# Last-row terms of an inverse transform on four row groups, and the output in seven transfers

## What was changed

The last row is copied four times, to the partitions 0, 32, 64 and 96, each copy with the chunks m and m + 4 alone (32 elements of 4 channels instead of all). The last-row terms are made in two groups, for the chunks 0 to 3 and 4 to 7, each with 32 matmuls: for each tile of the output four matmuls, from four row groups into four banks. They always start the sum of a bank, and the row products of `dsel` end it. So row products now have four banks, and column products four. The order of the groups on TensorE changes with it, the warm-up matmuls before the first group are three instead of four behind it, and ScalarE takes `final_copy(3)` before `z_copy(5)`. The output goes in seven transfers instead of six. Further up, `g_high(1, 1)` stands before `residual(1, 0)` on ScalarE, and `biases(0)` stands behind `copy_ga(0, 1)` on VectorE.

```diff
--- before.py
+++ after.py
@@ -139,7 +139,7 @@
         n_room = norm[:].rearrange("p g m -> p (g m)")
         n_d = C * LP
         dsel = n_room[:, 0:n_d].rearrange("p (o l) -> p o l", o=C)
-        last = wx[0:LP + QB].rearrange("p v b k n -> p (v b k n)")[:, 0:n_d].rearrange("p (o l) -> p o l", o=C)
+        last = wx[0:3 * LP + QB].rearrange("p v b k n -> p (v b k n)")[:, 0:n_d].rearrange("p (o l) -> p o l", o=C)
 
         u_room = u[:].rearrange("p v i j q -> p (v i j q)")
         warm_room = t_hl[:, 0, 0:512]
@@ -175,8 +175,8 @@
             return u_banks[s][v][:, 0:2 * KJ * K1].rearrange("p (h j i) -> p i j h", h=2, j=KJ)
 
         last_ps = fw[1]
-        zr_ps = bank[5:8]
-        zc_ps = bank[0:5]
+        zr_ps = [*bank[5:8], bank[0]]
+        zc_ps = bank[1:5]
 
         def const(name, rows=P):
             a, b = F32_CONSTS[name]
@@ -260,7 +260,7 @@
 
         LE = (0, 4, 8, 12, 15, K1)
         FINAL_POOL = tuple(S * k for k in range(3, ZCH - 2))
-        OUT = ((0, 2), (2, 4), (4, 5), (5, 6), (6, 7), (7, ZCH))
+        OUT = ((0, 2), *((k, k + 1) for k in range(2, ZCH)))
 
         def store_out(eng, a, b):
 
@@ -328,7 +328,8 @@
             store_x2(1)
             reload_x2(1)
             store_out(sp, 0, 2)
-            store_out(sp, 2, 4)
+            store_out(sp, 2, 3)
+            store_out(sp, 3, 4)
             store_out(sp, 4, 5)
             store_out(sp, 5, 6)
             store_out(sp, 6, 7)
@@ -529,9 +530,9 @@
                 act.wait_ge(zeroed, ALL_CLEARED)
                 for t in (0, 1):
                     n = len(range(t, K1, 4))
-                    ps = last_ps[C * t:C * t + QB, 0:C * n].rearrange("p (l o) -> p o l", l=n)
-                    nc.scalar.copy(last[0:QB, :, t:K1:4], ps)
-                    ins = nc.scalar.copy(last[LP:LP + QB, :, t:K1:4], ps)
+                    for m in range(4):
+                        ps = last_ps[C * t:C * t + QB, 0:C * n].rearrange("p (l h m o) -> p m h o l", l=n, h=2, m=4)
+                        ins = nc.scalar.copy(last[LP * m:LP * m + QB].rearrange("p (h m o) l -> p m h o l", h=2, m=4)[:, m, :, :, t:K1:4], ps[:, m])
                 ins.then_inc(last_scalar, 1)
 
             def d_start(a):
@@ -544,13 +545,13 @@
 
             def z_copy(k):
                 act.wait_ge(i1_ps, k + 1)
-                nc.scalar.copy(z[:, 2 * k:2 * k + 2], zr_ps[k % 3][:, 0:2 * S * W].rearrange("p (o n) -> p o n", o=2)).then_inc(z_done, 1)
+                nc.scalar.copy(z[:, 2 * k:2 * k + 2], zr_ps[k % 4][:, 0:2 * S * W].rearrange("p (o n) -> p o n", o=2)).then_inc(z_done, 1)
 
             def final_copy(k):
 
                 act.wait_ge(i2_ps, S * k + 1)
                 n = FINAL_POOL.index(S * k)
-                ps = zc_ps[S * k % 5][0:H, 0:4 * W]
+                ps = zc_ps[S * k % 4][0:H, 0:4 * W]
                 nc.scalar.copy(out_copies[:, n].rearrange("n (s o m) -> n s o m", s=S, o=2),
                                ps.rearrange("n (o s m) -> n s o m", o=2, s=S)).then_inc(out_copy, 1)
 
@@ -577,8 +578,8 @@
             relu(4, 0)
             g_high(1, 0)
             normalise(1, 1)
+            g_high(1, 1)
             residual(1, 0)
-            g_high(1, 1)
             residual(1, 1)
             relu(0, 1)
             relu(1, 1)
@@ -628,8 +629,8 @@
             z_copy(2)
             z_copy(3)
             z_copy(4)
+            final_copy(3)
             z_copy(5)
-            final_copy(3)
             final_copy(4)
             z_copy(6)
             final_copy(5)
@@ -838,9 +839,9 @@
                 dve.wait_ge(zeroed, ALL_CLEARED)
                 for t in (2, 3):
                     n = len(range(t, K1, 4))
-                    ps = last_ps[C * t:C * t + QB, 0:C * n].rearrange("p (l o) -> p o l", l=n)
-                    nc.vector.tensor_copy(last[0:QB, :, t:K1:4], ps)
-                    ins = nc.vector.tensor_copy(last[LP:LP + QB, :, t:K1:4], ps)
+                    for m in range(4):
+                        ps = last_ps[C * t:C * t + QB, 0:C * n].rearrange("p (l h m o) -> p m h o l", l=n, h=2, m=4)
+                        ins = nc.vector.tensor_copy(last[LP * m:LP * m + QB].rearrange("p (h m o) l -> p m h o l", h=2, m=4)[:, m, :, :, t:K1:4], ps[:, m])
                 ins.then_inc(last_vector, 1)
 
             def d_select(a):
@@ -861,7 +862,7 @@
                 n = 2 * k + q
                 dve.wait_ge(i2_ps, n + 1)
                 dst = res_parts[:, q, :, 2 * W * k:2 * W * (k + 1)].rearrange("n s (o m) -> n s o m", o=2)
-                ps = zc_ps[n % 5][0:H, 0:4 * W].rearrange("n (o s m) -> n s o m", o=2, s=S)
+                ps = zc_ps[n % 4][0:H, 0:4 * W].rearrange("n (o s m) -> n s o m", o=2, s=S)
                 nc.vector.tensor_tensor(dst, ps, dst, ALU.add).then_inc(out_done, 1)
 
 
@@ -885,10 +886,10 @@
             g_low(0, 0)
             copy_ga(0, 0)
             weights_high(0, 0)
-            biases(0)
             weights_low(0, 0)
             g_low(0, 1)
             copy_ga(0, 1)
+            biases(0)
             copy_ga(0, 2)
             prep_stats(1)
             copy_ga(0, 3)
@@ -1165,46 +1166,41 @@
 
             def back_product(m, o, q, l, waves, rhs, **edge):
                 at = 64 * q + LP * l
-                return nc.tensor.matmul(zr_ps[m % 3][at:at + LP, S * W * o:S * W * (o + 1)], waves[:, 4 * m + 2 * o + q], rhs[:, l], **edge)
+                return nc.tensor.matmul(zr_ps[m % 4][at:at + LP, S * W * o:S * W * (o + 1)], waves[:, 4 * m + 2 * o + q], rhs[:, l], **edge)
 
             def last_back(k):
                 if k == 0:
                     pe.wait_ge(back_ld, 16)
                     pe.wait_ge(last_scalar, 1)
                     pe.wait_ge(last_vector, 1)
+                    pe.wait_ge(d_selected, 1)
                 else:
-                    pe.wait_ge(z_done, k - 1)
+                    pe.wait_ge(z_done, k)
                 for o, q, l in BACK_TILES:
-                    for m in (k, k + 1):
+                    for m in range(k, k + 4):
                         at = slice(LP * (m - k), LP * (m - k) + QB)
-                        last_one = back_product(m, o, q, l, last[at], last_t[at], start=((m > k or k == 0) and o == 0), stop=(m == k and k > 0 and o == 1))
-                        ins = last_one if m == k else ins
-                return ins
+                        back_product(m, o, q, l, last[at], last_t[at], start=(o == 0), stop=False)
 
             def rows_back(k):
                 if k == 0:
                     pe.wait_ge(d_selected, len(LE) - 1)
-                if k >= 3:
-                    pe.wait_ge(z_done, k - 2)
                 for o, q, l in BACK_TILES:
-                    ins = back_product(k, o, q, l, dsel, first_t, start=(k > 0 and k % 2 == 0 and o == 0), stop=((k == 0 or k % 2 == 1) and o == 1))
-                if k > 0 and k % 2 == 0:
-                    ins = last_back(k)
+                    ins = back_product(k, o, q, l, dsel, first_t, start=False, stop=(o == 1))
                 ins.then_inc(i1_ps, 1)
 
             def columns_back(k):
                 pe.wait_ge(z_done, k + 1)
                 for q in range(2):
                     n = 2 * k + q
-                    if n >= 5:
-                        before = sum(m <= n - 5 for m in FINAL_POOL)
-                        if n - 5 in FINAL_POOL:
+                    if n >= 4:
+                        before = sum(m <= n - 4 for m in FINAL_POOL)
+                        if n - 4 in FINAL_POOL:
                             pe.wait_ge(out_copy, before)
                         else:
-                            pe.wait_ge(out_done, n - 4 - before)
+                            pe.wait_ge(out_done, n - 3 - before)
                 for q in range(2):
                     rows = slice(64 * q, 64 * q + 64)
-                    nc.tensor.matmul(zc_ps[(2 * k + q) % 5][0:H, 0:4 * W], second_t[rows], z[rows, 2 * k:2 * k + 2].rearrange("p o n -> p (o n)"),
+                    nc.tensor.matmul(zc_ps[(2 * k + q) % 4][0:H, 0:4 * W], second_t[rows], z[rows, 2 * k:2 * k + 2].rearrange("p o n -> p (o n)"),
                                      start=True, stop=True).then_inc(i2_ps, 1)
 
             pe.wait_ge(warm_ready, 1)
@@ -1324,16 +1320,17 @@
             bank_products(3, 1)
             bank_products(4, 0)
             bank_products(4, 1)
+            warm(3, zr_ps[2])
             last_back(0)
-            warm(4, zr_ps[2])
             rows_back(0)
             rows_back(1)
             columns_back(0)
             rows_back(2)
             columns_back(1)
             rows_back(3)
+            columns_back(2)
+            last_back(4)
             rows_back(4)
-            columns_back(2)
             columns_back(3)
             rows_back(5)
             columns_back(4)
@@ -1410,7 +1407,7 @@
         row_part, col_part, s = qb // S // 2, qb // S % 2, S - 1 - qb % S
         for k in range(K1 - 1):
             first[0, k * QB + qb, row_part, s] = back[col_part, k]
```

(2 more changed lines are left out.)

## What the kernel has to compute

```python
x = x + conv_branch(gn(x))     # 3x3 convolutions with weights mixed per sample, ReLU between
x = x + fourier_branch(gn(x))

def fourier_branch(x):         # x: (16, 32, 96, 96); 33 x 33 modes are kept
    X = einsum('bcnm,in,jm->bcij', x, Px_f, Pt_f)
    out_kept = einsum('bcij,coij->boij', X, R)          # R: complex, 32 x 32 x 33 x 33
    out = einsum('boij,in,jm->bonm', out_kept, Px_i, Pt_i)
    return real(out)
```

## Where the time went without the edit

| what | us |
|---|---|
| time, median of 3 runs (lowest, highest) | 125.81 (125.16, 125.86) |
| time of the profiled execution | 126.04 |
| span of its slowest core | 124.1 |
| TensorE busy | 110.5 (89%) |
| VectorE busy | 87.7 (71%) |
| ScalarE busy | 65.1 (52%) |
| GpSimd busy | 31.8 (26%) |
| share of TensorE in the chain that ended last | 59% |

### One profiled run, no edit

The page is one execution under the profiler, slowest core; times in us unless marked ns, Lnnn a source line. Parts: engine busy times, 40 slices in busy tenths (PEclk is TensorE's granted clock), DMA queues, the critical chain, the costliest instruction groups (busy, mean ns, idle before and its releaser), DMA issues.

```text
span 124.1 us, 3737 instructions; the slowest of 8 cores (122.5 to 124.1 us)
## 1 busy us (share of the span) xinstructions
PE 110.5 (89%) x1552; PEld 64.0 (52%) x1552; DVE 87.7 (71%) x218; ACT 65.1 (52%) x112; POOL 31.8 (26%) x45
## 2 busy tenths in 40 slices
PE   6998699699999999899999998999769979999920
PEld 2334454245535554455554557689649955463400
DVE  4375299998994999999795957997684973336160
ACT  4002894996678750691989521694691631334400
POOL 7001004454244070074376330710000000001700
PEclk9999999999999999999999999999999989999997
DMA  2999999999999960077000018991760000015496
GB/s 58 254 261 271 312 333 319 317 337 334 328 313 327 316 239 20 3 186 200 0 0 0 5 28 184 291 247 27 188 192 5 5 5 0 5 45 151 104 283 183
DMA packets 15200, 20.71 MB, mean 167 GB/s; under 512 B 7248, under 2 KB 11856, under 8 KB 15184
## 3 DMA queue, kind: packets, MB, share of 16 engines
q1 hardware_dynamic: 15184, 20.48, 56.0%
HBM read 15.76 MB, written 4.72 MB: 165 GB/s over the span
## 4 chain that ended last, share of the span: by engine, by line
PE 59%; DVE 15%; DMA 7%; ACT 6%; issue 5%; SPq 3%; POOL 1%; DVEq 1%; ACTq 0%
PE bank L1008 20%; PE bank L1168 8%; DMA wx<-in_weights 7%; PE bank L1146 7%; PE bank L992 6%; PE bank L1207 5%; PE bank L1080 3%; PE bank L1088 3%; ACT u L524 3%; DVE bst L786 2%; DVE xin L777 2%; PE bank L1064 2%; DVE g_room L707 2%; ACT t_hl L501 2%; PE bank L1009 1%
## 5 line engine op out<-in xcount | busy, mean ns | idle before, releaser
L1008 PE MATMUL bank<-g_room,kern 128*64 128x480 f16 x90 | 20.5, 369 | 1.6 <-DVE g_room L707 0.9
L1009 PE MATMUL bank<-g_room,kern 128*64 128x480 f16 (+1 forms) x90 | 19.9, 362 | 0.0
L1008 PE MATMUL bank<-o_room,kern 128*64 128x480 f16 (+1 forms) x90 | 19.3, 361 | 0.0
L1009 PE MATMUL bank<-o_room,kern 128*64 128x480 f16 (+1 forms) x90 | 19.3, 361 | 0.0
L358 POOL TENSOR_TENSOR o_room<-o_room 128x480 f16<-128x480 f32 (+3 forms) x16 | 12.8, 800 | 19.4 <-ACT o_room L477 18.8
L1008 PEld LDWEIGHTS bank<-g_room,kern 128*64 128x64 f16 x90 | 8.9, 109 | 9.8 <-issue 4.5
L992 PE MATMUL bank<-cst 128*128 128x512 f16 x53 | 13.8, 380 | 0.0
L865 DVE TENSOR_TENSOR o_room<-bank,o_room 96x384 f32<-96x384 f32 x13 | 6.6, 548 | 9.9 <-PE bank L1207 9.9
L1008 PEld LDWEIGHTS bank<-o_room,kern 128*64 128x64 f16 x90 | 9.1, 109 | 8.3 <-issue 2.2
L475 ACT ACTIVATE o_room<-bank,kb,wsc 128x480 f32<-128x480 f32 (+2 forms) x12 | 7.9, 676 | 7.7 <-PE bank L1009 7.5
L997 PE MATMUL bank<-t_hl 96*128 96x512 f16 x37 | 10.8, 459 | 1.2 <-DVE t_hl L868 1.2
(11 more groups left out here) (130 smaller groups left out, 206.9 us busy)
## 6 DMA issues: line engine op xcount, KB each, us to landing
corn<-in_corners SPq DMA_DIRECT2D x16, 544.0 KB, 17.5
xin<-in_x SPq DMA_DIRECT2D x6, 384.0 KB, 8.0
x_scratch<-xin SPq DMA_DIRECT2D x8, 288.0 KB, 5.2
o_room<-x_scratch SPq DMA_DIRECT2D x16, 144.0 KB, 3.2
out<-o_room SPq DMA_DIRECT2D x2, 576.0 KB, 4.3
out<-o_room SPq DMA_DIRECT2D x4, 288.0 KB, 3.6
wx<-in_weights SPq DMA_DIRECT2D x2, 288.0 KB, 8.7
corn<-in_corners SPq DMA_DIRECT2D x2, 272.0 KB, 18.2
```

The lines of the kernel that those rows point to most:

```text
L1008: nc.tensor.matmul(ps[0:64, 0:ng[0] * W], left[:, wp, d, :], lo[:, gp, a:a + ng[0], d:d + W], **edge)
L1009: ins = nc.tensor.matmul(ps[64:128, 0:ng[1] * W], right[:, wp, d, :], hi[:, gp, a:a + ng[1], d:d + W], **edge)
```

## Measured

Change in run time: -1.6%.

The kernel after takes 123.42 us (median of 4 runs, 122.70 to 123.74), the kernel before 125.64 us in the same comparison (4 runs, 125.16 to 125.86). The ratio is 0.9838, 95% interval 0.9804 to 0.9872: about 1.6% faster. By the ratio that is 2.0 us; the two medians lie 2.2 us apart.

What follows compares the result with a forecast made beforehand. TensorE was taken to set the end: 2.4 us out, 0.8 to 1.1 in, 0.3 given back, net 1.0 to 1.3 us; plus 0.2 us from output and 0.2 upstream. Forecast 124.3 us, range 123.3 to 125.5.

Steps and rivals of the forecast that it cites:

- fewer last-row groups on TensorE's chain: Inverse transform on TensorE: three groups of 0.80 us out (2.4 us), one larger in, leaving 1.3 to 1.6 us.
- the price of the large group: TensorE, one group of 32 last-row matmuls on four row groups: 0.8 us if four overlap, 1.1 us by record starts.
- the forecast 0.3 us: TensorE, inverse transform: splitting the double group of row products and the pair of column steps gives back 0.3 us.
- The first group: TensorE, before the selected products are ready: the first group of four replaces warm-up matmuls and should cost nothing.
- The copies of the last row: Sixteen smaller copies of the last row, made ahead of the last-row matmuls: should cost nothing.
- The tail: End of the kernel: storing each chunk by itself starts transfers earlier, worth about 0.2 us.
- The upstream moves: VectorE near conv 1: three moves avoid blocks beside GpSimd, but both blocks can return in the next step; counted 0.2 us.
- the copy of 2.43 us: Upstream copy that ran beside GpSimd's subtraction: it may get shorter, within the 0.2 us counted for the upstream moves.
- The strongest case on the other side: Moved bias and subtraction steps delay convolution 2's inputs by over 1 us and row groups don't overlap: about 126.5 us.

## Afterwards

### Why the prediction was right, and where its terms were off

The prediction said 124.3 us with a range of 123.3 to 125.5, faster by over 1% as the likeliest case. Measured were 123.42 us, ratio 0.9838. The direction and the main mechanism were right; the gain was 2.0 us by the ratio instead of the 1.5 forecast. That the total came so near has some luck in it: the inverse transform gave less than forecast, and two moved steps upstream, on VectorE and ScalarE, gave more. (The times of single experiments below come from two other comparisons, in which the kernel before took 126.33 and 126.18 us.)

**The main cause: fewer last-row groups on TensorE's chain.** The prediction said that TensorE sets the end of the inverse transform, and that taking three groups of 0.80 us out and putting one in shortens it. With the inverse and output part of the change alone the kernel took 125.23 us against 126.33 us (ratio 0.9909), and the stretch from the first row products to TensorE's end went from 14.77 to 13.87 us. That is 0.9 us of work gone from an engine that hardly waits there, and with the tail (from TensorE's end to the end of the span) this part carries 1.1 of the 2.0 us. The regrouping came with a new split of the banks and a new order, and no run separates them; the pieces of the chain of waits account for the 0.9 us by the groups.

**The step that was mis-sized: the price of the large group.** The one group of last-row terms left behind the first row products has 32 fp32 matmuls, 64 records in the trace, on four row groups of the array. (One such matmul lies on a part of the array of 32 rows by 32 columns: its row group follows from the partitions that it reads, its column group from the partitions that it writes.) It was put at 0.8 to 1.1 us, the upper end from the rate at which 32 records had started. It measured 1.21 us (a piece of 2.00 us less the 0.79 us of row products in it). The mean distance of starts was right, 16 ns against 17; left out was that the next group began only 0.2 us after the last start (108.3 and 108.53 us on core 4), as it had behind the smaller group before, so a start rate gives a lower bound of a group's length. The rest of the sum closes: 3 x 0.80 - 1.21 = 1.19 us, less the forecast 0.3 us for two groups of row products that no longer follow each other and column steps that no longer come in pairs, is the 0.9 us measured.

**The first group was said to cost nothing; it cost 0.2 us.** It was to fill time in which TensorE waits for the selected products. The timelines of the kernel before and of the kernel after, both on core 4 at a granted clock of 1.00 (start us, length us, instruction; the first line is the last group of mixing products, the last line the first row products):

```profile
99.03 1.47 PE L1146 MATMUL bank<-corn,u 128*32 128x128 f32 x42 [0.24 <-issue]
...
98.99 3.04 DVE L853 SCALAR_TENSOR_TENSOR norm<-bank,cst,norm 128x128 f32<-128x128 f32 x9 [0.23 <-ACT norm L543]
...
102.21 1.51 PE L1168 MATMUL bank<-bck,norm 128*32 128x192 f32 x32
```

```profile
98.30 1.47 PE L1147 MATMUL bank<-corn,u 128*32 128x128 f32 x42 [0.62 <-issue]
...
99.31 1.99 DVE L854 SCALAR_TENSOR_TENSOR norm<-bank,cst,norm 128x96 f32<-128x96 f32 x6 [0.24 <-ACT norm L544]
...
99.70 0.82 PE L993 MATMUL bank<-cst 128*128 128x512 f16 x3
...
100.45 1.28 PE L1169 MATMUL bank<-bck,wx 8*32 8x192 f32 x64
...
101.66 1.70 PE L1169 MATMUL bank<-bck,norm 128*32 128x192 f32 x32
```

In the kernel before, the selection was done at 98.99 + 3.04 = 102.03 us and the row products began 0.18 us behind it. In the kernel after, VectorE had it done at 99.31 + 1.99 = 101.30 us, but TensorE was still in its group and began the row products at 101.66, 0.36 us behind it. From the start of the last mixing products to the row products it is 3.36 us, against 3.18 us before on the cores with the same clock. The warm-up matmuls and the group together now take 0.75 + 1.21 us where the group and its warm-up matmuls had taken 0.81 + 0.97 us, and they are longer than the wait that they fill. The copies of the last row, twice as many and a quarter the size, were forecast to cost nothing. On the profiled cores ScalarE's eight took 1.81 us where four had taken 1.72, and VectorE's eight 1.84 us where four had taken 1.65; what these 0.1 to 0.2 us do to the start of the row products can't be told: from the first copy to the row products it took 5.4 to 6.5 us over the cores before and 5.3 to 6.0 after.

**The tail.** Forecast 0.2 us, measured 0.3 us (5.5 to 5.2 us from TensorE's end to the span's). With the output in six transfers in place of seven it was 5.35 us; how it divides between the seventh transfer and the more even pace of the chunks stays open.

**The upstream moves: 0.2 us forecast, 0.7 us measured.** This was the largest miss. The prediction spoke of three moves; the change has two, the bias step on VectorE and the subtraction's input `g_high(1, 1)` on ScalarE. The two alone took the kernel from 126.33 to 125.52 us (ratio 0.9947, interval 0.9913 to 0.9980), 0.7 us by the ratio. The prediction said that a VectorE step which stands still beside GpSimd would only hand the block to the next step. For the bias step that was wrong: the one that came into its place takes one input from PSUM and ran 0.62 us beside GpSimd, as it had without it (0.61), so a 1.18 us multiply became one of 0.18 us and the next subtraction grew by only 0.2 to 0.4 us. Alone this move gave 0.9967 (0.9931 to 1.0003), and 0.5 us in its stage on every core. For the earlier `g_high(1, 1)` the doubt was right, by another way: the copy of 2.43 us did become one of 1.70 us, as the prediction had thought possible and the second sample's statistics came 1.2 us earlier, but VectorE then waited 1.42 us for GpSimd's low half of the ReLU, so nothing of it shows in the stages behind; a small effect of it on the time stays open.

**The strongest case on the other side** was that the row groups don't overlap and the moved steps delay convolution 2 by over 1 us, 126.5 us. The first half fell. With the second group put on one row group, chunk by chunk, its 64 records took 2.73 us instead of 1.21 on the one core whose clock held; the kernel took 128.61 us (ratio 1.0204 to the kernel before), part of it by a lower clock on the other cores. On four row groups they do stand side by side. The second half came true at its first step and cost nothing: counted from VectorE's first subtraction, ScalarE started its first full ReLU of convolution 1 at 8.1 to 8.3 us instead of 6.3 to 6.5 on every core, 1.8 us later, but it waited less between the next ones and began the fourth at 15.7 to 15.9 us instead of 16.2 to 16.4.

### What to carry to other kernels

When a chain is one engine without gaps, count what it does: matmuls with few contraction rows are cheap if neighbours in the program lie on different 32 x 32 parts of the array, so gather them from as many row groups as there are banks to take them (here four), and put the loop over row groups or column groups inside. Price such a group by a measured group, not by the rate of its starts. A VectorE step that stands still beside GpSimd is worth swapping with one that reads PSUM; and an operation moved earlier is worth only what the next wait on another engine leaves of it.

### What the runs showed of the hardware

- Order inside a group of small matmuls matters more than their number. The same 64 records with 8 contraction rows took 1.21 us over four row and four column groups, 2.73 us over four column groups of one row group, and 90 ns each at full clock when four matmuls in a row used the same part of the array. What sets the 43 ns for a record in the second case isn't shown.
- The clock fell with the badly packed matmuls. In the two kernels that put the second last-row group on one row group, the granted clock fell from 1.00 to 0.50 during or behind the group, on all eight cores of one and on seven of the other, though TensorE shows as busy without a gap, and whole chunks behind it ran at half speed (row products in 1.51 instead of 0.86 us). With the group on four row groups it stayed at 1.00 in that stretch on all eight cores of three profiled kernels. Why it fell isn't shown.
- GpSimd's subtraction held up a tiny two-input VectorE multiply of 16 columns for 0.8 to 1.0 us (0.98 to 1.18 against 0.18 us), and left a step with a PSUM input of 384 columns alone (0.62 us beside it, 0.61 without).
